# Node one-hots of a graph kernel: narrow operations per round in place of wide ones per 17 rounds

**Profiler page.** The page is one execution under the profiler, slowest core; times in us unless marked ns, Lnnn a source line. Parts: engine busy times, 40 slices in busy tenths (PEclk is TensorE's granted clock), DMA queues, the critical chain, the costliest instruction groups (busy, mean ns, idle before and its releaser), DMA issues. The chain is left out here.

```text
span 1442.4 us, 10213 instructions
## 1 busy us (share of the span) xinstructions
PE 436.4 (30%) x1903; PEld 269.3 (19%) x1903; DVE 798.8 (55%) x1639; ACT 156.2 (11%) x450; POOL 885.6 (61%) x841
## 2 busy tenths in 40 slices
PE   4998756521111212121211112121211111120296
PEld 2554433310010101010100101010101001010175
DVE  6913999855454545545454545455454545455465
ACT  1222222100000000000000000000000000000056
POOL 0000000177777777777777777777777777777574
PEclk9999555555555555555555555555555555555599
DMA  3222110256566565656565665656565655655556
GB/s 89 71 71 72 36 36 18 75 180 206 186 200 200 195 205 188 203 191 205 184 203 183 206 199 189 208 194 200 194 204 183 204 196 190 202 191 195 169 159 190
DMA packets 79707, 240.50 MB, mean 167 GB/s; under 512 B 17822, under 2 KB 24971, under 8 KB 79691
## 3 DMA queue, kind: packets, MB, share of 16 engines
q0 software_dynamic: 39984, 109.24, 26.4%
q1 hardware_dynamic: 39706, 131.09, 25.2%
HBM read 124.30 MB, written 115.95 MB: 167 GB/s over the span
## 5 line engine op out<-in xcount | busy, mean ns | idle before, releaser
L364 POOL DMA_INDIRECT ring<-h_rows,nbr_now x782 | 835.1, 1068 | 500.0 <-ACT nbr_now L606 262.1
L893 DVE SCALAR_TENSOR_TENSOR runmax<-runmax,same_now,ring 128x256 f32<-128x256 f32 x782 | 381.0, 487 | 523.0 <-DMA ring<-h_rows,nbr_now 501.6
L512 PE MATMUL tp<-hot_i,hot_p 128*128 128x50 bf16 x782 | 40.9, 218 | 820.0 <-DVE hot_i L870 820.0
L512 PEld LDWEIGHTS tp<-hot_i,hot_p 128*128 128x128 bf16 x782 | 34.8, 119 | 852.2 <-DVE hot_i L870 852.2
L868 DVE TENSOR_TENSOR hot_p<-iota,node_p 128x2176 bf16<-128x2176 bf16 x46 | 111.4, 2422 | 4.9 <-issue 4.3
L492 PE MATMUL mm_ps<-w_cat,xt 128*125 128x256 f32 x200 | 103.5, 671 | 23.0 <-ACT xt L417 23.0
L697 DVE TENSOR_TENSOR ring<-ring 128x256 f32<-128x256 f32 (+5 forms) x238 | 105.1, 442 | 3.5
L698 DVE TENSOR_TENSOR ring<-ring 128x256 f32<-128x256 f32 (+5 forms) x238 | 104.5, 439 | 0.0
L406 PE MATMUL mm_ps<-w_cat,xt 128*125 128x256 f32 x200 | 93.9, 620 | 0.6
L417 ACT COPY xt<-xt_ps 128x250 f32<-128x250 f32 x150 | 55.3, 369 | 349.6 <-PE xt_ps L388 300.3
L606 ACT COPY nbr_now<-nbr 128x17 int32 (+1 forms) x46 | 9.4, 207 | 643.2 <-DVE runmax L893 643.2
(11 more groups left out here) (109 smaller groups left out, 364.0 us busy)
## 6 DMA issues: line engine op xcount, KB each, us to landing
running_max<-runmax SPq DMA_DIRECT2D x92, 640.0 KB
running_max<-runmax SPq DMA_DIRECT2D x46, 512.0 KB
running_max<-runmax SPq DMA_DIRECT2D x46, 384.0 KB, 3.1
ring<-h_rows,nbr_now POOLq DMA_INDIRECT x782, 2.9
x_again<-in_x SPq DMA_DIRECT2D x50, 125.0 KB
runmax<-in_x SPq DMA_DIRECT2D x10, 560.0 KB
h_rows<-runmax SPq DMA_DIRECT2D x10, 560.0 KB
out_y<-base SPq DMA_DIRECT2D x10, 560.0 KB
```

Of the source, the lines that this page charges most:

```text
L364: pool.indirect_dma_start(ring[:, h * HR + r, :], None, h_dram, bass.IndirectOffsetOnAxis(ap=nbr_now[:, h, r:r + 1], axis=0)).then_inc(s_r ...
L512: ins = pe.matmul(cnt_ps, hot_p[:, h, r, :], hot_i[:, h, r, :], start=False, stop=False, skip_group_check=True)
L893: dve.scalar_tensor_tensor(out=runmax[:, slot, :], in0=runmax[:, slot - 1 if slot else 2 * HR - 1, :], scalar=same_now[:, h, r:r + 1], in1 ...
```

**Starting point.**

| | before |
|---|---|
| time, median of 3 (lowest, highest) | 1447.52 us (1447.5, 1450.52) |
| span of the profiled execution | 1442.4 us |
| POOL busy | 885.6 us (61%) |
| DVE busy | 798.8 us (55%) |
| PE busy | 436.4 us (30%) |
| ACT busy | 156.2 us (11%) |
| DMA queue of POOL's gathers, share of 16 engines | 26.4% |
| one gather's issue on POOL, 600 to 1300 us: shortest, median, longest | 942, 946, 3173 ns |
| seven gathers that began inside a `hot_p` operation, three between 900 and 966 us and four between 1000 and 1100 us: time above 0.95 us | 1.60, 1.17, 1.61, 1.60, 1.07, 1.60, 2.22 us |

**Computes.**

```python
# x: (6250, 256) f32; src, dst: 100,000 edges; src = node that receives, dst = neighbour
h          = relu(x[dst] @ fc_w + fc_b)                 # one row per edge
aggregated = segment_max(h, src, num_segments=6250)     # then max with 0
y          = concat([x, aggregated], axis=1) @ weights_matrix
out        = layernorm(x + y, axis=-1)
```

**Change tried.** Each pair of wide `is_equal` operations (17 x 128 and 17 x 50 elements, with the node numbers broadcast) becomes 34 narrow ones, one pair for each round. Each compares the row 0, 1, 2, ... with one f32 scalar per partition, taken from a tile `node_now` that ACT fills for each half, as it does for `same_now`. The narrow operations are spread over the four groups of a half, ahead of each group's wait for its rows; so the semaphore that lets PE count a half is raised with the last group, not the first. In the last body they are all made at its start.

```diff
-        node_p = sb("node_p", [P, ROUNDS], BF16)
-        node_i = sb("node_i", [P, ROUNDS], BF16)
+        node_p = sb("node_p", [P, ROUNDS], F32)
+        node_i = sb("node_i", [P, ROUNDS], F32)
+        node_now = sb("node_now", [P, 2, 2, HR], F32)
...
-        SAME_DECODED = 6
+        NODES_DECODED = 12
...
+            def stage_nodes(h, t):
+                act.copy(node_now[:, h, 0, :], node_p[:, bass.ds(t, HR)])
+                return act.copy(node_now[:, h, 1, :], node_i[:, bass.ds(t, HR)])
...
-            act.wait_ge(s_dec, SAME_DECODED)
+            act.wait_ge(s_dec, NODES_DECODED)
             for h in range(2):
-                stage_same(h, h * HR).then_inc(s_same, 1)
+                stage_same(h, h * HR)
+                stage_nodes(h, h * HR).then_inc(s_same, 1)
...
                     stage_neighbours(h, 2 * HR * (i + 1) + h * HR)
+                    stage_nodes(h, 2 * HR * (i + 1) + h * HR)
                     stage_same(h, 2 * HR * (i + 1) + h * HR).then_inc(s_staged, 1)
...
-            def one_hots(i, h):
-                t0 = 2 * HR * i + HR * h
-
-                dve.wait_ge(s_hot_free, 2 * i + h + 1)
-                dve.tensor_tensor(hot_p[:, h, :, :], iota[:, :].unsqueeze(1).to_broadcast([P, HR, P]),
-                                  node_p[:, bass.ds(t0, HR)].unsqueeze(2).to_broadcast([P, HR, P]), ALU.is_equal)
-                dve.tensor_tensor(hot_i[:, h, :, :], iota[:, 0:NT].unsqueeze(1).to_broadcast([P, HR, NT]),
-                                  node_i[:, bass.ds(t0, HR)].unsqueeze(2).to_broadcast([P, HR, NT]),
-                                  ALU.is_equal).then_inc(s_hot, 1)
+            def one_hots(i, h, rounds):
+                if rounds.start == 0:
+
+                    dve.wait_ge(s_staged, 2 * i + h + 1)
+                    dve.wait_ge(s_hot_free, 2 * i + h + 1)
+                for r in rounds:
+                    dve.tensor_scalar(hot_p[:, h, r, :], iota[:, :], node_now[:, h, 0, r:r + 1], None, ALU.is_equal)
+                    ins = dve.tensor_scalar(hot_i[:, h, r, :], iota[:, 0:NT], node_now[:, h, 1, r:r + 1], None, ALU.is_equal)
+                if rounds.stop == HR:
+                    ins.then_inc(s_hot, 1)
...
-                    if g == 0:
-                        if last and h == 1:
-                            node_rows()
-                        else:
-                            one_hots(i, h)
-                            if last:
-
-                                one_hots(i, 1)
+                    if not last:
+                        one_hots(i, h, rounds)
+                    elif g == 0 and h == 0:
+
+                        one_hots(i, 0, range(HR))
+                        one_hots(i, 1, range(HR))
+                    elif g == 0:
+                        node_rows()
```

**Forecast.** POOL's gather issues were taken to bound the rounds. From 1447.5 us, minus 71 for wide one-hot stalls plus 9 for narrow ones gave 1385, set at 1382 because some bursts meet no gather; 1366 to 1408 us in 8 of 10 cases.

**Effect.** Faster: a run takes 5.4% less time than it did.

The changed kernel takes 1370.86 us (median of 4 runs, 1369.94 to 1372.34) against 1448.1 us before (median of 4 runs): a ratio of 0.9464, with a 95% interval of 0.9451 to 0.9478. That is 77 us less. The profiled execution took 1371.65 us with a span of 1368.9 us, 73.5 us shorter than the span before.

What follows compares the result with a forecast made beforehand.

Steps and rivals of the forecast that it cites:

- What bounds the rounds: In the rounds: POOL, issuing 782 gathers one after another, sets the pace; a half's index staging and DVE's work have slack.
- The size of what was lost: Gather issues: 95 us of stalls, 71 us from wide one-hots (1.55 us in each of 46 halves), 24 us from the maxima.
- What the narrow operations cost: Gathers beside the 34 narrow operations: 0.1 us for two or three gathers, 0.2 us per half, 9 us in all.
- bursts that meet no gather: Narrow bursts in the rounds: some fall where no gather begins, so the forecast goes from 1385 to 1382 us.
- that shortness brings the gain: One-hots in the rounds: a gather is held at most for one short narrow operation; 71 us of stalls go, 9 return.
- A single-source operation holds POOL as well, but again only to its own end: Gathers beside one-input DVE operations: held until that operation ends, as in 0.99 us for one begun inside a 0.57 us operation.
- Gets in between two operations: Gather begun inside the 2.42 us one-hot: POOL is held until it ends, then proceeds although the second wide operation runs.
- the prediction's own way to slower: POOL can't get in between unwaited narrow operations: four 1.3 us bursts hold gathers 2.7 us per half, 1500 us; slower 0.05.

**Why the prediction was right on the time and wrong on the reason.**

**The main cause.** The kernel went from 1448.1 to 1370.9 us because the new one-hot operations read one tensor from SBUF and the old ones two. A gather that POOL begins inside a DVE operation with two inputs in SBUF can't go on until that operation ends; the gathers' issues summed to 835.1 us before and 760.3 us after, and the span fell by 73.5 us. The proof is the old kernel with one edit, the row 0, 1, 2, ... read from PSUM in place of SBUF: its wide operations still took 2.42 us, and the kernel took 1365.6 us with none of 126 gathers held. The Trainium skill, page "SBUF — State Buffer", section "Who interferes with whom", says that a DVE instruction with two SBUF inputs contends with a GpSimd instruction that reads SBUF. The traces agree: a gather that began inside such an operation took 2.56 us, and gathers beside the same operation with one input in PSUM took 0.95 us.

**What bounds the rounds: right.** The prediction took POOL as the pace setter, and everything else (VectorE's extra work, the later count on TensorE, two more ScalarE copies per half) as slack. In the changed kernel and six variants the span less the gathers' issues stayed between 605.5 and 608.6 us, although VectorE's busy time went from 732 to 902 us.

**The size of what was lost: nearly right.** It put 1.55 us per half, 71 us in all, on the wide one-hots and 24 us on the maxima. The full timeline from 295 us on gives 77 us in 45 gathers for the one-hots and 16 us for the maxima. The maxima also read two tensors from SBUF, and their loss stayed: 16 us in the changed kernel too.

**What the narrow operations cost: the term was too large.** It allowed 9 us, two or three gathers per half held by 0.1 us. Measured were 37 gathers in all the 46 halves, at most 0.07 us each, some 2 us together. Of the 11 us between the forecast 1382 us and the measured 1370.9 us, 6 are the larger loss before and 7 this term; the prediction's 3 us for bursts that meet no gather went the other way.

**The step that failed: that shortness brings the gain.** The prediction took one-input and two-input operations for equals ("A single-source operation holds POOL as well, but again only to its own end") and saw the gain in the operations' length. As told of short operations the quoted sentence holds. It rested on one gather of 0.99 us beside a 0.57 us operation of the decoding, 0.04 us above a free one; in six of the traces seven gathers beside one-input operations of the decoding (0.55 or 0.57 us) took 0.97 to 1.00 us, and each ended 0.81 to 0.82 us after the operation. In the changed kernel 37 gathers were held by a narrow one-input operation and ended 0.82 us after it. It works the other way too: 314 of the 1564 narrow operations took more than 0.30 us, up to 0.51 us, and 294 of these ended within 0.06 us after the end of a gather; of the narrow two-input ones 22 took more than 0.30 us. But the sentence doesn't hold for every one-input operation. With one wide one-input pair per half (1.34 us for the larger) none of 68 gathers that met it was held, and with the same pair in f32 (2.48 us, the length of the old operation) none of 133; the kernels took 1370.6 and 1366.4 us, although they were wide. And shortness alone gives little: with narrow operations at the same places but two SBUF inputs the kernel took 1425.7 us, so shortness and spreading together are worth 22 us, and the second input's removal the other 55. That the sum came out near the measured time for another reason than the one given was luck.

**"Gets in between two operations": only partly so.** It held for the wide pairs: all 42 held gathers examined between 295 and 1270 us went on after the first operation, while the second ran. In the bursts of narrow two-input operations 77 gathers were held through two to six of them, up to 0.89 us, and one through 64, for 10.2 us; each went on after the last operation of its burst. Here the prediction's own way to slower, that POOL doesn't get in between narrow operations, was at work. It did not strike in the change because a gather held by a narrow one-input operation went on after that one.

**The spreading was worth nothing that can be measured.** With all 34 narrow one-input operations of a half in one burst the kernel took 1368.4 us, ratio 0.9457 against 0.9464, and the intervals overlap.

**Left open.** Why POOL gets in between a wide pair, and within a burst of narrow two-input operations only early on, isn't settled. Nor is which one-input operations hold a gather. The same page of the Trainium skill says that one-input operations in a two-port mode hold the pair as well. The traces agree in so far as some one-input operations held gathers and others did not, but they don't show the mode. By an estimate from their times, the decoding's operation that held (782 f32 elements in 0.57 us) read 5.5 bytes per ns in each partition, and the wide ones that did not hold read 3.2 (2176 bf16 in 1.34 us) and 3.5 (2176 f32 in 2.48 us); no run varied this alone. With the narrow one-input operations in one burst, only one gather in 191 lost as much as 0.03 us; that the others met them at harmless moments is likely, since in the changed kernel a narrow operation held only those whose point of holding, 0.14 us after their start, fell into its last 0.08 us, but it wasn't tested.

**What to carry to other kernels.**

Where GpSimd issues indirect DMAs back to back and sets the pace, look at the number of SBUF inputs of whatever VectorE runs beside it: an equality with a broadcast operand can become one with a scalar per partition, or one input can lie in PSUM, and VectorE may become busier for it without harm. Cutting a two-input operation into many short ones is no substitute: a gather can then wait for the rest of the burst. The long issues are found in the timeline by their ends, which here stood 0.81 to 0.82 us behind the end of a VectorE operation. When a change alters form, length and place together, a right sum is no evidence for its reason; one edit at a time told them apart.

**What the runs showed of the hardware that was not expected.**

- A DVE `tensor_tensor` of 2.42 us holds a gather's issue when both inputs are in SBUF (2.56 us) and not when one is in PSUM (0.95 us).
- Short two-input operations back to back can hold POOL far longer than one of them lasts: a gather took 1.83 us in a burst of ten operations of 0.28 and 0.20 us, and one took 11.19 us in a burst of 68.
- Some one-input operations hold a gather too, others don't: held beside the decoding's 782 or 748 32-bit elements per partition in 0.57 or 0.55 us (7 gathers, up to 1.00 us) and beside 128 bf16 elements per partition in 0.25 us (up to 1.02 us); not held beside 17 x 128 elements in 1.34 us (bf16) or 2.48 us (f32).
- An operation doesn't hold from its recorded start. The two-input `hot_p` operations of the old kernel let gathers pass whose point of holding, 0.14 us after their start, fell into the operation's first 0.14 us, and held all from 0.20 us on; the maxima (0.49 us) let them pass up to 0.23 us.
- A one-input `tensor_scalar` over 17 x 128 bf16 elements per partition took 1.34 us, and 2.48 us when it read f32. For 128 and for 50 elements it started every 0.15 us: at these sizes the length no longer counted.
